# A route table laid out by slot, and the hand-over into an expert stage rearranged

### What does this kernel compute?

```python
xn = _layernorm(x)
# attention: scores = q k^T * scale, causal mask, softmax, times v, then Wo
# routing, over T = 8192 tokens, E = 32 experts, K = 6, C = 96 slots per expert:
probs = softmax(masked_scores)                 # only the best 3 of 8 groups kept
topk_w, topk_idx = top_k(probs, 6)             # weights times 16
pos  = running count of the token within its expert, in token order
slot = where(pos < C, expert * C + pos, dropped)
xb   = rows of xn gathered by slot             # (E, C, 512)
g, u = split(xb @ w_gate_up)                   # 352 columns each
yb   = (silu(g) * u) @ w_down
out  = x + attention(xn) + sum_k topk_w * yb[slot] + shared_expert(xn)
```

### Which lines change?

The table is laid out slot after slot (address `pos * 32 + expert`), so that each of the 96 partitions reads its 32 experts as one run of 256 bytes. The counting matrices `before` and `ones` are scaled by 32 for it. The first four gathers are issued in the expert stage by GpSimd after the wait on `ids`, and no longer in stage one. The `cmask` load, the memsets of `mx`, of `bias` and of the ones row of both key buffers are made in stage one. In the last chunk the last two of the four parts of the q/k load are issued only when the table has been written. In the expert stage ten score pieces and their maxima stand ahead of expert 0, and the transposes of expert 0's rows behind them; the other pieces are spread over the 30 experts that follow.

```diff
-            sp.dma_start(t["tab"].rearrange("(e s) w -> s e w", s=CAP), empty[:]).then_inc(tab_init, 16)
+            sp.dma_start(car["bias"][:, CH - P:CH], t["cmask"]).then_inc(car["bias_in"], 16)
+            sp.dma_start(t["tab"].rearrange("(s e) w -> s e w", e=E), empty[:]).then_inc(tab_init, 16)
...
                     for part in range(JC):
+                        if part == 2:
+                            sp.wait_ge(tab_out, 16 * NT * TOPK * NC)
                         load_qk(sp, t, car, 0, 0, part)
...
-            pool.wait_ge(acc_done, NC * NACC)
-            pool.wait_ge(qkv_out, 80 * NC)
-            pool.wait_ge(hlo_done, NC * FM)
-            pool.wait_ge(xn_out, 16 * NC)
-            pool.wait_ge(car["tok_in"], 16)
-            for n in range(NQ - 1):
-                gather_rows(nc, t, car, n)
...
-            act.dma_start(car["ids"], t["tab"].rearrange("(e s) w -> s e w", s=CAP)).then_inc(car["tok_in"], 16)
+            act.dma_start(car["ids"], t["tab"].rearrange("(s e) w -> s e w", e=E)).then_inc(car["tok_in"], 16)
...
-            V.memset(ones[:], 1.0).then_inc(init_v, 1)
+            V.memset(ones[:], float(E)).then_inc(init_v, 1)
...
-            V.tensor_copy(before[:], uppf[:]).then_inc(init_v, 1)
+            V.tensor_scalar(before[:], uppf[:], float(E), None, ALU.mult).then_inc(init_v, 1)
...
-                    V.tensor_scalar(ovf[:], pos[:], float(CAP), NOSLOT, ALU.is_ge, ALU.mult)
-                    link(V.tensor_tensor(slt[:], pos[:], slot_e.unsqueeze(1).to_broadcast([P, NT, E]), ALU.add), c)
+                    V.tensor_scalar(ovf[:], pos[:], float(CAP * E), NOSLOT, ALU.is_ge, ALU.mult)
+                    link(V.tensor_tensor(slt[:], pos[:], iota_e.unsqueeze(1).to_broadcast([P, NT, E]), ALU.add), c)
...
                 glu(5)
+                if not nxt:
+                    V.memset(car["mx"][:], LOWEST).then_inc(init_v, 1)
+                    V.memset(car["bias"][:, 0:CH - P], 0.0).then_inc(init_v, 1)
+                    dve.wait_ge(acc_done, NC * NACC)
+                    for kst in car["kst"]:
+                        V.memset(kst[R3:R3 + 1, :].bitcast(F32), 1.0).then_inc(init_v, 1)
...
+        AHEAD_OF_ROWS = 10
+
         def upto(e):
-            return NM * e // (LAST + 1)
+            return AHEAD_OF_ROWS + (NM - AHEAD_OF_ROWS) * (e - 1) // LAST if e else 0
...
-        LEAD = 2
+        def lead(e):
+
+            return 2 if e else AHEAD_OF_ROWS
...
-            sp.dma_start(bias[:, CH - P:CH], t["cmask"]).then_inc(cst_in, 16)
             for n in range(1, NQ):
                 load_weights(sp, t, n, wgu[n], wdn[n], w_in[n])
...
+            pool.wait_ge(car["tok_in"], 16)
+            for n in range(NQ):
+                gather(n)
             pool.wait_ge(car["base_out"], 16 * NC)
-            gather(NQ - 1)
...
-            V.memset(mx[:], LOWEST).then_inc(init_v, 1)
             V.memset(neg[:].bitcast(F32), 0.0).then_inc(init_v, 1)
-            V.memset(bias[:, 0:CH - P], 0.0).then_inc(init_v, 1)
-            for p in range(2):
-                V.memset(kst[p][R3:R3 + 1, :].bitcast(F32), 1.0).then_inc(init_v, 1)
-            dve.wait_ge(cst_in, 16)
-            dve.wait_ge(init_v, 5)
+            dve.wait_ge(init_v, 1)
+            dve.wait_ge(car["bias_in"], 16)
...
-            rows(0)
             for e in range(E):
                 todo = quota(e)
                 for n in todo:
                     piece(n)
+                if not e:
+                    rows(0)
```

More of the change, by code:

```diff
@@ L94, in carried @@
             "xb": [four[0:CAP, q, :] for q in range(NQ)], "ids": sb("ids", [CAP, E, 2], U32)[:],
-            "psum2": [[spare[:, g, q] for q in range(2)] for g in range(2)],
+            "bias": sb("bias", [P, CH]), "mx": sb("mx", [P, MROW, JC]),
+            "bias_in": sem("bias_in"), "psum2": [[spare[:, g, q] for q in range(2)] for g in range(2)],
             "num": [four[:, q, :] for q in range(2)], "den": [four[:, 2 + q, :] for q in range(2)],
@@ L173, in stage_a @@
         ones = sb("ones", [P, P], BF16)
-        cst = sb("cst", [P, 2 * E + NG * NG + NT])
+        cst = sb("cst", [P, E + NG * NG + NT])
         qk_hi = sb("qk_hi", [P, NKV + 1, CH], F32R)
@@ L305, in stage_a @@
         iota_e = cst[:, 0:E]
-        slot_e = cst[:, E:2 * E]
-        tri = cst[:, 2 * E:2 * E + NG * NG].rearrange("p (a b) -> p a b", b=NG)
-        tok0 = cst[:, 2 * E + NG * NG:]
+        tri = cst[:, E:E + NG * NG].rearrange("p (a b) -> p a b", b=NG)
+        tok0 = cst[:, E + NG * NG:]
         x_d = t["x"].rearrange("(c t p) d -> c p t d", p=P, t=NT)
@@ L936, in carried_to_b @@
     return {"qst": car["qst"], "kst": car["kst"],
-            "vst": two("vst", [P, NKT, HD]), "mx": sb("mx", [P, MROW, JC]), "neg": sb("neg", [P, 2, HD], F32R),
-            "negt": sb("negt", [P, 2, HD], F32R), "bias": sb("bias", [P, CH]),
+            "vst": two("vst", [P, NKT, HD]), "mx": car["mx"], "bias": car["bias"], "neg": sb("neg", [P, 2, HD], F32R),
+            "negt": sb("negt", [P, 2, HD], F32R),
             "ysb": [sb(f"ysb{q}", [CAP, D]) for q in range(NQ)], "qk_in": car["qk_in"],
@@ L980, in stage_m @@
         mps = ps("mps_m", [P, R, CH])
-        cst_in = sem("cst_m")
         init_v = sem("init_m")
@@ L1111, in _ @@
                 todo = quota(e)
-                for n in todo[:LEAD]:
+                for n in todo[:lead(e)]:
                     reduce(n)
@@ L1116, in _ @@
                 V.tensor_tensor(hid[e % 2][:], sil[e % 2][:], ups[0:CAP, 0:I], ALU.mult).then_inc(hid_done, 1)
-                for n in todo[LEAD:]:
+                for n in todo[lead(e):]:
                     reduce(n)
@@ L1190, in _ @@
                         down(e - 1, k)
-                assert len(todo) <= R
+                assert not e or len(todo) <= R
             turn_hidden(E - 1)
@@ L1864, in host_constants @@
     tri = np.tril(np.ones((NG, NG), np.float32), -1).reshape(-1)
-    row = np.concatenate([np.arange(E), np.arange(E) * CAP, tri]).astype(np.float32)
+    row = np.concatenate([np.arange(E), tri]).astype(np.float32)
     cst = np.concatenate([np.tile(row, (P, 1)), (np.arange(P)[:, None] + P * np.arange(NT)[None, :])], 1)
```

### What did one profiled run look like?

How to read it: one execution, slowest core, us unless ns; L and a number is a source line. 1 busy time by engine, 2 the same in 40 slices (tenths; PEclk the granted TensorE clock), 3 DMA queues, 4 the chain that set the end, 5 groups by cost and what they waited for, 6 DMA issues and landing times. The chain is left out here.

```text
span 3524.3 us, 57377 instructions
## 1 busy us (share of the span) xinstructions
PE 3451.1 (98%) x19864; PEld 2227.0 (63%) x19864; DVE 2166.8 (61%) x5314; ACT 1605.0 (46%) x3331; POOL 2068.9 (59%) x1598
## 2 busy tenths in 40 slices
PE   7999999999997999999999999999999999999999
PEld 5788787877876555555555555555555555555487
DVE  6455454545543333677777777777777777777444
ACT  3232222223221111566666666666666666666611
POOL 0332432333244232688878978797889789878800
PEclk9999999999998999999999999999999999999999
DMA  6223233323325998322022212212320222030187
GB/s 181 93 98 119 93 104 113 104 93 101 121 75 145 318 307 270 68 68 62 23 68 65 52 36 68 65 34 57 68 62 25 69 65 64 23 81 28 31 306 246
DMA packets 265834, 358.70 MB, mean 102 GB/s; under 512 B 95452, under 2 KB 105308, under 8 KB 265624
## 3 DMA queue, kind: packets, MB, share of 16 engines
q1 hardware_dynamic: 235912, 326.38, 31.1%
q0 software_dynamic: 17920, 12.82, 1.8%
q10 hardware_dynamic: 11792, 16.82, 1.3%
HBM read 234.18 MB, written 121.38 MB: 101 GB/s over the span
## 5 line engine op out<-in xcount | busy, mean ns | idle before, releaser
L1528 ACT ACTIVATE prb<-banks 128x512 f32<-128x512 f32 (+3 forms) x2560 | 1158.6, 560 | 638.0 <-PE banks L1625 632.6
L1552 DVE TENSOR_REDUCE mx<-banks 128x1 f32<-128x512 f32 x1496 | 957.6, 681 | 333.6 <-PE banks L1610 333.6
L397 POOL DMA_INDIRECT tab_s<-pay,slot x384 | 377.5, 983 | 745.0 <-DVE tokf L695 480.0
L1470 POOL TENSOR_TENSOR rows<-rows,prb 128x1024 f32<-128x1024 f32 x252 | 595.8, 2389 | 0.0
L1555 DVE CUSTOM_DVE_ANT_0 banks<-banks,bias 128x384 f32<-128x384 f32 x981 | 498.7, 525 | 116.1 <-PE banks L1610 114.9
L1637 PE MATMUL ops<-prb,vst 128*32 128x512 f32 (+3 forms) x5120 | 557.2, 534 | 3.2 <-POOL prb L1451 3.2
L1625 PE MATMUL banks<-w_hi,x_hi 97*128 97x512 f32 (+2 forms) x1280 | 494.8, 397 | 2.3 <-DVE ones_b L1545 1.7
L1625 PE MATMUL banks<-w_lo,x_lo 97*128 97x512 f32 (+2 forms) x1280 | 484.5, 396 | 1.2 <-ACT prb L1528 0.5
L1610 PE MATMUL banks<-x_lo,w_lo 96*128 96x512 f32 (+2 forms) x1280 | 463.6, 375 | 0.0
L1610 PE MATMUL banks<-x_hi,w_hi 96*128 96x512 f32 (+2 forms) x1197 | 436.9, 377 | 0.0
L752 PE MATMUL acc<-x_hi,w_hi 128*128 128x512 f32 x1088 | 430.5, 396 | 6.3 <-DVE qk_lo L597 6.3
(11 more groups left out here) (174 smaller groups left out, 4205.5 us busy)
## 6 DMA issues: line engine op xcount, KB each, us to landing
wgu<-in_e_gu SPq DMA_DIRECT2D x24, 1408.0 KB
rows<-in_x SPq DMA_DIRECT2D x16, 1024.0 KB
xn_s<-rows SPq DMA_DIRECT2D x16, 1024.0 KB, 5.1
y_sb<-in_x SPq DMA_DIRECT2D x16, 1024.0 KB
q_hi_s<-qk_hi SPq DMA_DIRECT2D x16, 1024.0 KB
q_lo_s<-qk_lo SPq DMA_DIRECT2D x16, 1024.0 KB
base<-y_sb SPq DMA_DIRECT2D x16, 1024.0 KB
w_hi<-q_hi_s SPq DMA_DIRECT2D x64, 256.0 KB, 8.2
```

The source lines that it names most:

```text
L397: nc.gpsimd.indirect_dma_start(t["tab"], bass.IndirectOffsetOnAxis(ap=slot[:, i, k:k + 1], axis=0), pay[:, i, k, :], None, bounds_check=E ...
L1470: nc.gpsimd.tensor_tensor(acc4, acc4, prb[:, slot(bg, n, pr)], ALU.add).then_inc(add_done, 1)
L1528: nc.scalar.activation(prb[:, slot(bg, k, h // 2), h % 2, q0:CH], bank("score", bg, GROUP * k + h)[:, q0:CH], ACT.Exp, scale=SCALE).then_i ...
L1552: V.tensor_reduce(mx[:, h * NKT + qt, j:j + 1], held[:, 0:wr], AX.X, ALU.max).then_inc(mred_done, 1)
```

### How fast was the old version?

| what | us |
|---|---|
| median of three runs | 3511.58 (3509.11 to 3514.94) |
| the profiled execution: its own time | 3526.04 |
| its span in the trace | 3524.3 |
| last chunk: first and last issue of the 24 q/k loads for the attention (SyncE, about 0.47 us each) | 1112.17, 1124.06 |
| last chunk: last entry written to the table, issued for 0.97 us | 1122.02 |
| last matmul of stage one | 1127.60 |
| store of `base` issued | 1128.82 |
| `ids` load issued, and its time to landing | 1130.23, 5.8 |
| gathers of the stretch from 1100 to 1172 us, median to landing | 7.1 |
| TensorE's granted clock, 1120 to 1145 us, and 1145 to 1160 us | 0.72, 0.78 |
| TensorE busy over the span | 3451.1 (98%) |
| end of the expert stage: last work of VectorE ends, next block starts | 1420.11, 1420.45 |

### Faster or slower?

The kernel needs nearly the same time, 0.38% less.

The changed kernel takes 3500.04 us (median of 7 runs, 3498.17 to 3501.83). The kernel before takes 3510.73 us over the 7 runs beside it (3507.83 to 3516.57), 3512.34 us over 23 runs and 3513.89 us over 19 runs beside the experiments. The ratio is 0.9962, 95% interval 0.9953 to 0.9972, so about 13 us (10 to 17) by the ratio and 10.7 us by the two medians.

A forecast was written before the change was run, and what follows sets the result against it. TensorE was taken to bound the kernel everywhere except the border before the expert stage, where it idles 17.0 us. Savings of 4 + 2 + 1 + 2.3, about 9.5 us, gave 3502 us, range 3495 to 3510.

The forecast's parts named there:

- 4 + 2 + 1 + 2.3: Border and expert stage: transposes 4 us earlier, warmer clock 2, smaller work ahead of expert 1 1, fewer later pieces 2.3.
- Stage one is held open by the gathers, and is no longer: Border: TensorE idles 17.0 us; the gathers, and perhaps all 4.3 us from the last gather to block close, leave stage one.
- SyncE closes stage one, 5 us after the last matmul: Stage one's end: table written near 1127 us, twelve q/k loads and `base` store end near 1133; expert stage starts 11.5 us earlier.
- The gathers land 7 us after their issue: Expert 0's gather, issued near 1133.5, lands near 1141 us, so transposes come some 4 us earlier, not 11.5.
- The pieces warm TensorE's clock, 2 us: Border: ten pieces fill part of the wait and warm the clock for expert 0's products, worth about 2 us.
- Less work ahead of expert 1, 1 us: Expert stage, before expert 1: smaller work ahead of it saves 1 us.
- Seven or eight pieces fewer later in the expert stage, 2.3 us: Expert stage: about twelve pieces before expert 1, formerly five; seven or eight fewer later, at 0.3 us each, give 2.3 us.
- The faster read of `ids` is hidden under SyncE's issues: Border: the quicker `ids` read is covered by SyncE's issues and has no term in the sum.
- The memsets moved into stage one cost a few tenths: Stage one: moved memsets, 1.76 us each for the key rows, fit VectorE's gaps but for a few tenths.
- The way to the other side: First experts: DMA full, rows near 1147, expert 1's weights past 1157, time about 3514 us; chance of over 0.2% slower 0.05.

### Why was the prediction right, and where it was not?

The forecast was 3502 us, with 3495 to 3510 as the range; 3500.04 us was measured. The forecast's terms for the border and the expert stage (4 + 2 + 1 + 2.3 = 9.3 us, rounded to 9.5) came close to the 10.7 us of the medians, and to the 9.4 us that the traces show for these stretches. In part this was luck: one term was too small (4 us where 7.1 came), one came to nothing (2 us), one was too large (2.3 us where 1.0 came), and some 4 to 5 us of stage one had no term at all.

**The main cause.** Two parts of the change carry it. One is that the first gathers are issued in the expert stage: with them alone put back into stage one the kernel takes 3505.8 us, 5.8 us more than the changed kernel, and in the trace the stretch from stage one's last matmul to the end of the expert stage is 7.0 us longer. The other is that the table is laid out by slot: with that alone undone the changed kernel takes 3506.7 us, 6.7 us more, of which the trace shows 5.4 us in stage one and 1.2 us in the stretch, and as the only change to the kernel before it gives 7.5 us (3506.3 against 3513.9 us). Holding back half of the q/k loads is worth 2.9 us (3503.0 us without it). The ten pieces ahead of expert 0 are worth nothing that the times resolve (3500.2 us without them). The experiments were timed in other sets than the changed kernel. By the ratios to the kernel before of each set the four are worth 7.4, 4.9, 3.2 and 0.4 us, each ratio with about 3.5 us to either side, so the times do not say which of the two main parts is the larger.

Undone one by one the four come to 15.5 us by the times, against 10.7 us for the whole, and in the traces' stretch alone to 12.8 us against 9.4 us. A reason that fits, argued and not shown by a run, is that the table's completion, the read of `ids`, the gathers and the block's close are one chain, in which one part's gain can be had only if the others have made room for it.

**Stage one is held open by the gathers, and is no longer: right.** TensorE stood idle for 17.0 us between its last matmul and expert 0 before. It now idles 2.3 us at the border and 3.2 us more for the gathered rows. With the gathers put back the idle time was 13.0 us.

**SyncE closes stage one, 5 us after the last matmul: the right engine, the wrong time.** The next block began after 2.3 us. The prediction let the table be written 4 us after its last entry was issued; it took 1.5 us in this trace (7.2 before, and 1.2 to 4.2 in the other traces with the loads held back). So SyncE could start the twelve held-back loads 4.3 us ahead of the last matmul's end, where 1 us was expected; the last entry had also been issued 0.8 us earlier relative to that matmul than before. They ended 1.2 us after it and delayed the `base` store by about 0.5 us: it followed VectorE's last rows after 0.6 us and not 0.1. With the loads not held back at all the next block began after 1.8 us. So SyncE does close the block, and the held-back loads cost 0.5 us there and not the 4 us or so that the prediction gave them.

**The gathers land 7 us after their issue: right.** Expert 0's transposes started 6.75 us after the first gather's issue. Together with the earlier close, expert 0's transposes start 7.1 us sooner relative to stage one's last matmul, where 4 us were forecast.

**The pieces warm TensorE's clock, 2 us: wrong.** This was a step of the sum and nothing came of it. The ten pieces are score pieces of the attention that TensorE now forms while it waits for expert 0's rows. Window table after the change (columns: engine busy times with counts, granted clock, DMA share, GB/s):

```profile
1113.10:1117.50 4.40, 4.07 (x10) 2.66 (x10) 3.35 (x18) 0.00 (x0) 2.92 (x3) 0.50 1.06 258
1117.50:1120.70 3.20, 0.00 (x0) 0.00 (x0) 0.80 (x4) 0.00 (x0) 1.04 (x2) 0.50 1.06 399
1120.70:1126.80 6.10, 5.42 (x12) 2.94 (x13) 0.00 (x0) 0.49 (x1) 0.98 (x1) 0.51 1.03 346
1126.80:1130.40 3.60, 3.60 (x19) 2.14 (x17) 0.79 (x2) 0.95 (x2) 0.00 (x0) 1.00 1.05 301
```

The granted clock was 0.50, that is 1.2 GHz, through the ten pieces, through the 3.2 us of idleness behind them, and for another 6 us of expert 0's products. The eight gate products took 4.74 us, against 4.98 us before and 2.58 us for expert 1's at 2.4 GHz. With the pieces spread evenly again, and 10.3 us of idleness ahead of the rows, they took 4.54 us.

**Less work ahead of expert 1, 1 us: right.** From expert 0's transposes to expert 1's gate product it was 1.3 us less, 0.8 of it a wait for weights that is gone.

**Seven or eight pieces fewer later in the expert stage, 2.3 us: mis-sized.** It was 1.0 us. Seven pieces moved ahead, but the order of the pieces is fixed, and the seven that no longer follow expert 1's gate product are narrow: three of 256 columns and four of 384, where 48 of the 83 pieces have 512. The price of 0.3 us each came from a row in which three pieces take 0.92 us; the seven that moved gave 0.14 us each.

**The faster read of `ids` is hidden under SyncE's issues: wrong, and this is the step that failed most.** It treated the layout as a matter of that one read. The same layout is also that of the store which fills the table at the start, and there 3072 pieces of 8 bytes held SyncE up for 4.36 us and the load of the second chunk's x with it; TensorE's one long wait in stage one, for `qk_lo` from VectorE, was 6.3 us for it and is 2.1 us now. Moving that store behind the x load, in the old layout, brought the wait to 2.0 us. The read itself was not hidden either: in the old layout it took 8.2 us beside the q/k loads and cost 1.2 us of the border; in the new one it took 4.8 us.

**The memsets moved into stage one cost a few tenths: mis-sized.** TensorE waits 0.9 us for `y_sb` behind them in the last chunk, once; no such wait shows in the trace with the layout alone changed, which leaves the memsets where they were.

**The way to the other side did not come.** Rows and weights were not starved, though DMA was full (share 1.03 to 1.06 in the windows above): the rows landed within 7 us and expert 1 waited for no weights.

### What carries over to other kernels?

When a change alters the layout of a table, list every transfer that touches it, also the one that only fills it, and look at what stands behind each in its queue: here a 24 KB store in 8-byte pieces cost more (5.4 us of stage one in the trace) than the late read of the same table (1.2 us of the stretch). Ask what closes a block before pricing what is done in it: in these traces indirect DMAs issued just ahead of a block's end were paid twice, once for their issue and once for the wait until the block may close. Price moved work by the items that really leave the long stretch, not by a mean of its rows.

### What was not expected of the hardware?

The store in 3072 pieces landed 10.9 us after its issue and the one in 96 runs 4.6 us, and the 1 MB store behind it in 12.6 and in 6.6 us; with 24 KB moved either way it is the number of pieces that counts. The Trainium skill names two costs of small descriptors in "DMA: Bandwidth & Descriptors", Why small descriptors are slow (HBM only): a fixed overhead per packet inside the engine and 32 bytes of descriptor metadata per operation. The traces agree in direction and do not separate the two.

A block that GpSimd leaves with gathers in flight seems to close only when they have landed, and some 2 us after that. Before, it closed 4.3 us after the last gather's issue had ended, and with the layout alone changed 4.4 us after; in both traces DMA was otherwise nearly idle, and the gathers landed 3.1 us after they had been issued, where the trace gives it. With the gathers put back into the changed kernel it closed 7.8 us after; there the q/k loads and the `base` store were in flight, and the last gather landed after 6.5 us. From the last landing to the next block it is 2.2 us with the layout alone changed and 2.3 us with the gathers put back. This is read from three traces; no run isolated it.

TensorE's granted clock stood at 0.50 when it resumed after the pause of 2.3 us at the border; it had been 1.00 in the 5.9 us up to stage one's last matmul. With the q/k loads not held back, and with the old layout, the pause was 1.8 and 2.0 us, the first three pieces still ran in 0.59 us where they take 0.98 us in the changed kernel, and the clock fell while the ten pieces ran (0.57 and 0.63 over them). Nothing of this reached the time: the rows of expert 0 came later than the pieces ended in each.
